# A decoder layer with routed experts: other search, other lists, other evictions

**Trace summary.** How to read it: one execution, slowest core, us unless ns; L and a number is a source line. 1 busy time by engine, 2 the same in 40 slices (tenths; PEclk the granted TensorE clock), 3 DMA queues, 4 the chain that set the end, 5 groups by cost and what they waited for, 6 DMA issues and landing times. The chain is left out here.

```text
span 1314.1 us, 22048 instructions
## 1 busy us (share of the span) xinstructions
PE 1137.6 (87%) x7592; PEld 677.8 (52%) x7592; DVE 1011.7 (77%) x2733; ACT 685.4 (52%) x1363; POOL 511.2 (39%) x712
## 2 busy tenths in 40 slices
PE   5589999999999999999999999999984116999994
PEld 2454555545555554444545454544333005988984
DVE  6588888888887889898989898988833884676651
ACT  6035555554545656666666666666760103566551
POOL 5556475574755443223232332411021013444432
PEclk9669999999998999999999999999997556999997
DMA  5551542534416435152524333243012303644422
GB/s 170 112 114 31 117 105 58 114 80 100 114 50 146 118 94 114 50 113 65 114 86 109 91 87 98 73 93 79 2 49 85 113 5 100 172 105 111 109 25 24
DMA packets 90480, 118.06 MB, mean 90 GB/s; under 512 B 13089, under 2 KB 60257, under 8 KB 90242
## 3 DMA queue, kind: packets, MB, share of 16 engines
q1 hardware_dynamic: 84226, 108.12, 32.2%
q0 software_dynamic: 6144, 8.52, 3.9%
HBM read 48.76 MB, written 16.91 MB: 50 GB/s over the span
## 5 line engine op out<-in xcount | busy, mean ns | idle before, releaser
L748 ACT ACTIVATE probs<-ps_st 128x512 f32<-128x512 f32 (+3 forms) x1024 | 476.3, 518 | 339.7 <-PE ps_st L589 335.7
L609 PE MATMUL ps_p<-kst,qst 63*128 63x512 f32 (+3 forms) x1024 | 384.1, 434 | 16.7 <-DVE mx L836 11.6
L589 PE MATMUL ps_st<-qst,kst 64*128 64x512 f32 (+3 forms) x1024 | 359.1, 418 | 8.6 <-ACT probs L748 7.5
L834 DVE TENSOR_REDUCE mx<-ps_p 128x1 f32<-128x512 f32 x512 | 322.3, 680 | 13.2 <-PE ps_p L609 11.8
L589 PEld LDWEIGHTS ps_st<-qst,kst 64*128 64x128 f32 x1024 | 164.8, 186 | 259.5 <-ACT probs L748 201.1
L570 PE MATMUL ps_o<-probs,vals 128*32 128x512 f32 (+3 forms) x2048 | 232.9, 527 | 13.8 <-POOL probs L480 13.8
L836 DVE CUSTOM_DVE_ANT_0 ps_p<-ps_p,tri 128x128 f32<-128x128 f32 (+3 forms) x512 | 237.6, 514 | 8.2 <-PE ps_p L609 7.1
L609 PEld LDWEIGHTS ps_p<-kst,qst 63*128 63x128 f32 x1024 | 171.5, 188 | 45.4 <-DVE mx L836 19.7
L427 POOL TENSOR_SCALAR lnw<-mv 128x4 f32<-128x4 f32 x24 | 4.8, 198 | 347.5 <-DVE mv L820 347.5
L480 POOL TENSOR_SCALAR_AFFINE_SELECT probs<-probs 128x512 f32<-128x512 f32 x128 | 79.2, 634 | 87.9 <-ACT probs L748 87.5
L1199 PE MATMUL moe_ps_y<-moe_w,moe_hid_h 128*128 128x256 f32 x512 | 94.6, 283 | 0.0
(11 more groups left out here) (204 smaller groups left out, 1872.0 us busy)
## 6 DMA issues: line engine op xcount, KB each, us to landing
qst<-qk_h SPq DMA_DIRECT2D x64, 256.0 KB, 4.7
kst<-qk_h SPq DMA_DIRECT2D x64, 256.0 KB, 5.0
qst<-qk_l SPq DMA_DIRECT2D x32, 256.0 KB, 5.5
kst<-qk_l SPq DMA_DIRECT2D x32, 256.0 KB, 5.1
moe_w1r<-in_w_dram SPq DMA_DIRECT2D x8, 1024.0 KB, 5.6
moe_w2r<-in_w_dram SPq DMA_DIRECT2D x8, 1024.0 KB, 8.9
xin<-in_x_dram SPq DMA_DIRECT2D x8, 512.0 KB, 4.5
xres<-in_x_dram SPq DMA_DIRECT2D x8, 512.0 KB, 3.9
```

The costliest lines, as they stand in the source:

```text
L589: last = nc.tensor.matmul(out, kst[rows, t % 2, pair, kt * P:(kt + 1) * P], qst[rows, t % 2, pair, lo:S], start=True, stop=not masked)
L609: last = nc.tensor.matmul(ps_p1[:, i % 3, 0:keys], qst[rows, t % 2, pair, qt * P:(qt + 1) * P], kst[rows, t % 2, pair, 0:keys], start=True ...
L748: nc.scalar.activation(probs[:, kt, j, 0:n], ps_st[:, i % 2, 0:n], ACT.Exp, scale=float(DH) ** -0.5).then_inc(exp_done, 1)
L834: nc.vector.tensor_reduce(mx[:, g % 2, at:at + 1], bank, AX.X, ALU.max).then_inc(max_done, 1)
```

**Starting point.**

- time, median of 3: 1317.51 us
- the profiled execution's own time: 1315.83 us
- its span: 1314.1 us
- TensorE busy: 1137.6 us (87%)
- VectorE busy: 1011.7 us (77%)
- ScalarE busy: 685.4 us (52%)
- GpSimd busy: 511.2 us (39%)
- mean granted TensorE clock: 0.936

**Computes.**

```python
x = x + attn(layernorm(x), ...)                    # causal, 16 heads of 16
q = layernorm(x) @ w_q.T + b_q; k = ctx @ w_k.T + b_k; v = ctx @ w_v.T + b_v
x = x + softmax(mask(q k / 4)) v @ w_o.T + b_o
scores = softmax(layernorm(x) @ router_w + router_b)      # 4096 x 8
G, idx = top_k(scores.T, 512)                             # per expert
h = relu(toks[idx] @ w1 + b1); eo = h @ w2 + b2           # per expert
y = zeros.at[idx].add(eo * G); x = x + y
```

**Change tried.** Scores. They are turned by TensorE first, so that a partition holds one expert's scores of one sixteenth of the tokens: a score tile of 128 x 2 x 128 and one candidate per partition in place of eight. A comparison then counts into `cnt` in the same instruction, and the loop is written out. The ranks come from scans along the free axis, started at sums over the partitions, and are turned back.

Lists. The token numbers go from 32 partitions to 128 by a product with a spreading matrix and two short VectorE operations in place of a DMA. VectorE begins splitting the first expert's weights only when the first gathers have been issued, and TensorE begins with half of them split.

Cross layer. ScalarE evicts the query projection (the mask's factor moves to GpSimd), the values and the transposed normed rows. The value bias leaves the values: its product with `w_o` is added to the output bias once, in a new step "bo".

```diff
+def by_scalar(s):
+    return s[0] == "xt3" or (s[0] in ("qk", "v") and is_cross(s[1]) and (s[0] == "v" or s[2] == 0))
...
+                        else:
+                            link(nc.gpsimd.tensor_tensor(out=src, in0=src, in1=some_key[:, :], op=ALU.mult))
...
+                    elif kind == "bo":
+                        for k in range(KT):
+                            last = nc.tensor.matmul(bank[:, 0:C], bv_wide[:, k, :], wo_raw[:, k * C:(k + 1) * C], ...)
...
+                    elif kind == "xt3":
+                        nc.scalar.activation(xnt[:, k, :], bank, ACT.Copy).then_inc(h_done, 1)
+                    elif kind == "v":
+                        act.wait_ge(pv_done, GROUPS * (t - 1))
+                        for i in range(2):
+                            last = nc.scalar.activation(out, bank[:, i * C:(i + 1) * C].rearrange(...), ACT.Copy)
+                    elif kind == "qk" and s[2] == 0:
+                        nc.scalar.activation(rope[:, r, :], bank, ACT.Identity, bias=bqk[:, side, r:r + 1]).then_inc(h_done, 1)
...
-                            nc.vector.scalar_tensor_tensor(out=rope[:, r, :], in0=bank, scalar=bqk[:, side, r:r + 1],
-                                                           in1=some_key[:, :], op0=ALU.add, op1=ALU.mult).then_inc(m_free, 1)
...
-                            if is_cross(t):
-                                last = nc.vector.tensor_tensor(out=out, in0=src, in1=bv[:, :].rearrange("p (h d) -> p h d", h=H), op=ALU.add)
...
-                        nc.vector.tensor_copy(xnt[:, s[2], :], bank).then_inc(m_free, 1)
...
-            def listed(e):
-                sp.wait_ge(id_ready, e + 1)
-                sp.dma_start(ids[:, e, :], id_tok[:, e, :]).then_inc(ids_moved, 16)
...
             gather(0)
+            pool.sem_inc(gathers_begun, 1)
             gather(1)
...
+            for h in range(2):
+                last = nc.tensor.transpose(ps_a[:, 0, h * P:(h + 1) * P], logits[:, h * NT // 2:(h + 1) * NT // 2, :]..., ident[:, :])
+            for k in range(BITS):
+                pe.wait_ge(cnt_ready, k + 1)
+                nc.tensor.matmul(ps_h[:, 0, 0:1], same[:, :], cnt[:, :], start=True, stop=True).then_inc(cnt_sum, 1)
...
-                after(nc.vector.tensor_tensor(out=ge[:, :, :], in0=score[:, :, :],
-                                              in1=cand[:, :].bitcast(F32).unsqueeze(2).to_broadcast([P, E_N, NT]), op=ALU.is_ge))
-                    nc.vector.tensor_reduce(cnt[:, :], ge[:, :, :], AX.X, ALU.add).then_inc(cnt_ready, 1)
...
+                    nc.vector.tensor_scalar(out=ge[:, :, :], in0=score[:, :, :], scalar1=cand[:, 0:1].bitcast(F32), scalar2=0.0,
+                                            op0=ALU.is_ge, op1=ALU.add, accum_out=cnt[:, :]).then_inc(cnt_ready, 1)
+                link(nc.vector.tensor_scalar(out=thr[:, :], in0=cand[:, :], scalar1=bit, scalar2=bit >> 1,
+                                             op0=ALU.bitwise_xor, op1=ALU.bitwise_or))
+                dve.wait_ge(cnt_sum, k + 1)
+                link(nc.vector.tensor_scalar(out=won[:, :], in0=ps_h[:, 0, 0:1], scalar1=float(CAP), scalar2=float(bit),
+                                             op0=ALU.is_ge, op1=ALU.mult))
+                link(nc.vector.tensor_tensor(out=cand[:, :], in0=thr[:, :], in1=won[:, :], op=ALU.bitwise_or))
...
+            def column_ids(e):
+                link(nc.vector.tensor_tensor(out=id_wide..., in0=ps_a[:, 0, 64:64 + LO]..., in1=quarter..., op=ALU.mult))
+                nc.vector.tensor_reduce(ids[:, e, :], id_wide..., AX.X, ALU.add).then_inc(ids_ready, 1)
...
-            for part_ in range(4):
-                low_w(0, part_)
+            dve.wait_ge(gathers_begun, 1)
+            for half in range(2):
+                low_w(0, half)
             for k in range(KT):
                 low_tokens(0, k)
+            for half in range(2, 4):
+                low_w(0, half)
```

More of the change, by code:

```diff
@@ L59, in high_first @@
 def high_first(s):
-    return s[0] in ("xt", "ot") or (s[0] == "qk" and is_cross(s[1]) and s[2] == 1)
+    return s[0] in ("xt", "ot") or (s[0] == "qk" and is_cross(s[1]) and s[2] == 1) or by_scalar(s)
+def by_scalar(s):
+    return s[0] == "xt3" or (s[0] in ("qk", "v") and is_cross(s[1]) and (s[0] == "v" or s[2] == 0))
 def program():
@@ L138 @@
 M = ordinals(STEPS, lambda s: s[0] in M_KINDS)
+BY_M = sorted(M, key=M.get)
 HI = ordinals(STEPS, high_first)
+FREED = ordinals(STEPS, lambda s: s[0] in M_KINDS and not by_scalar(s))
 PO = ordinals(STEPS, pooled)
@@ L243, in attention @@
         w_ready = sem("w_ready")
+        bv_spread = sem("bv_spread")
         stats_ready = sem("stats_ready")
@@ L282, in p1_tile, with evicted @@
             return n % 2, n // 2 % TT, n // 8
+        def evicted(engine, s):
+            if by_scalar(s):
+                engine.wait_ge(h_done, HI[s] + 1)
+            else:
+                engine.wait_ge(m_free, FREED[s] + 1)
         def m_bank(s):
@@ L466, in run @@
                         t, side, r = s[1:]
-                        pool.wait_ge(m_free, M[s] + 1)
+                        if is_cross(t):
+                            pool.wait_ge(h_done, HI[s] + 1)
+                        else:
+                            evicted(pool, s)
                         if t > 0:
@@ L780, in _ @@
             act.wait_ge(small_loaded, 80)
+            for k in range(KT):
+                last = nc.scalar.activation(bv_wide[:, k, :], half_neg[:, 0:1].to_broadcast([P, P]), ACT.Identity, bias=bv[:, k:k + 1], scale=0.0)
+            last.then_inc(bv_spread, 1)
             for s in STEPS[scores:]:
@@ L976, in mixture @@
         HI, LO = 32, 16
-        BITS, UNROLL = 30, 6
-        SC = E_N * NT
+        BITS = 30
         top = sb("top", [P, NT], F32)
         tot = sb("tot", [P, NT], F32)
[L981 to L994, removed]
+        score = sb("score", [P, 2, P], F32)
+        ge = sb("ge", [P, 2, P], BF16)
+        thr = sb("thr", [P, 1], I32)
+        cand = sb("cand", [P, 1], I32)
+        won = sb("won", [P, 1], I32)
+        cnt = sb("cnt", [P, 1], BF16)
+        above = sb("above", [P, 2, P], F32)
+        tied = sb("tied", [P, 2, P], F32)
+        sums = sb("sums", [P, 2, 2], BF16)
+        begins = sb("begins", [P, 2, 2], F32)
+        need = sb("need", [P, 1], F32)
+        up_above = sb("up_above", [P, 2, P], F32)
+        up_tied = sb("up_tied", [P, 2, P], F32)
+        picked = sb("picked", [P, 2, P], F32)
+        rank = sb("rank", [P, 2, P], F32)
         place = sb("place", [P, E_N, NT], I32)
@@ L997, in mixture @@
         place_lo = sb("place_lo", [P, E_N, NT], I32)
-        ones = sb("ones", [P, P], BF16)
+        one = sb("one", [P, P], F32)
         before = sb("before", [P, P], BF16)
+        own_row = sb("own_row", [P, E_N], BF16)
+        same = sb("same", [P, P], BF16)
+        same_before = sb("same_before", [P, P], BF16)
+        spread = sb("spread", [HI, P], F32)
+        quarter = sb("quarter", [P, 4], F32)
         iota = sb("iota", [P, HI], I32)
@@ L1036, in mixture @@
         cnt_sum = sem("cnt_sum")
-        pre_in = sem("pre_in")
-        pre_out = sem("pre_out")
+        score_turned = sem("score_turned")
+        sums_ready = sem("sums_ready")
+        begins_ready = sem("begins_ready")
+        rank_ready = sem("rank_ready")
+        place_turned = sem("place_turned")
         hot_ready = sem("hot_ready")
@@ L1092, in _ @@
             for op in (
-                lambda: nc.gpsimd.memset(ones[:, :], 1.0),
+                lambda: nc.gpsimd.memset(one[:, :], 1.0),
                 lambda: nc.gpsimd.memset(before[:, :], 1.0),
@@ L1139, in _ @@
         def _(pe):
-            pe.wait_ge(consts, 1)
[L1142 to L1153, removed]
+            pe.wait_ge(scored, 1)
+            for h in range(2):
+                last = nc.tensor.transpose(ps_a[:, 0, h * P:(h + 1) * P], logits[:, h * NT // 2:(h + 1) * NT // 2, :].rearrange("p t e -> p (t e)"), ident[:, :])
+            last.then_inc(score_turned, 1)
+            for k in range(BITS):
+                pe.wait_ge(cnt_ready, k + 1)
+                nc.tensor.matmul(ps_h[:, 0, 0:1], same[:, :], cnt[:, :], start=True, stop=True).then_inc(cnt_sum, 1)
+            pe.wait_ge(sums_ready, 1)
+            nc.tensor.matmul(ps_h[:, 1, 0:4], same_before[:, :], sums[:, :, :].rearrange("p k h -> p (k h)"), start=True, stop=False)
+            for k in range(2):
+                nc.tensor.matmul(ps_h[:, 1, 2 * k + 1:2 * k + 2], same[:, :], sums[:, k, 0:1], start=False, stop=(k == 1))
+            for h in range(2):
+                last = nc.tensor.matmul(ps_h[:, 0, 0:1], same[:, :], sums[:, 0, h:h + 1], start=(h == 0), stop=(h == 1))
+            last.then_inc(begins_ready, 1)
+            pe.wait_ge(rank_ready, 1)
+            for h in range(2):
+                last = nc.tensor.transpose(ps_a[:, 1, h * P:(h + 1) * P], rank[:, h, :], ident[:, :])
+            last.then_inc(place_turned, 1)
+            pe.wait_ge(consts, 1)
```

(103 more changed lines are left out.)

93 lines of the change are left out of this document (58 added, 35 removed).

**After the run.** New time over old: 0.985, so faster.

The changed kernel takes 1297.51 us (median of 4 runs, 1295.27 to 1300.23), the kernel before 1317.83 in the runs beside it: a ratio of 0.985, 95% interval 0.9824 to 0.9876, so 16 to 23 us faster. The forecast was 1296 us, inside 1288 to 1304.

The account below looks back on a forecast made before the run. Between attention and experts a serial VectorE, TensorE and GpSimd chain was taken to bound, in the cross layer busy TensorE; 14 - 1 + 0.8 + 1.3 + 3 + 3 = 21 us gained, so 1296 us, range 1288 to 1304.

Parts of the forecast that it names:

- The search: 30-step search between attention and experts: one counting comparison replaces comparison and reduction, 1.63 to about 1.17 us a step, gain 14 us.
- Turning the scores first: Before the search: turning the scores through TensorE costs 1 us.
- The ranks: After the search: 7.8 us become about 7 with half-size flag passes and scans, four plain passes, two transposes; gain 0.8 us.
- The lists without a DMA trip: Expert's token list: small product and two short VectorE operations, about 0.7 us, replace the 2.04 us DMA trip; gain 1.3 us.
- The gathers: Second gather, 5.07 us while VectorE split weights: the split now waits for the first gathers; gain 3 of 4 us.
- The cross layer: VectorE gives up about 4.6 us of evictions per turn, but TensorE is busy 63.01 of 64 us; gain 3 us over eight turns.
- The way to the other side: Cross layer: ScalarE's evictions delay exponentials some 5 us per turn; 40 us lost against 18 gained, 1339 us; chance of slower 0.03.

**Why the prediction was right, and where its terms were not.**

The total was right: 21 us forecast, 20.3 us in the spans, and its largest term carried it. That it is so close is partly luck: by the stretches of the profile three terms were forecast too high (the search by 2.0 us, the cross layer by 1.4, the lists by 2.4) and three too low (the gathers by 4.0, the ranks by 0.5, the turning by 0.4). **The main cause of the gain is the search: 48.99 us became 36.99, and 9.5 of these 12 us come from counting inside the comparison.** With the count taken out into a VectorE instruction of its own, on the same turned scores, the kernel took 1306.87 us instead of 1297.51 and the search 46.47. Turning the scores is what allows it, since with one expert per partition a single running count suffices, and the candidate is one number per partition.

Term by term:

- *The search, 14 us.* It gave 12.0: a step of 1.23 us where 1.17 was forecast. The forecast started from 1.63 us, an average that holds the gaps of the old loop; it put 0.45 us in place of a comparison and a reduction of 0.85 and took off 0.06 for the gaps. The gaps did go: inside the loop a step lasted 1.56 us, and only the four steps that end a round of six lasted 2.02 to 2.07. From the start of the comparison to the start of TensorE's product it is now 0.54 us for 0.93, about as much less as was forecast, although the two parts were mis-sized (the counting comparison 0.48 us and not 0.31, its read 0.09 and not 0.14). What was lacking is behind the product: VectorE takes up its result 0.30 us after the product's start, for 0.23 before, and over 30 steps that is the missing 2 us. With the count taken out again it was also 0.30; its reason was not looked for. Of the 2.5 us that are not the count, about 2 are the four gaps; this is read from the traces, and no run has the written-out loop alone.
- *Turning the scores first, a cost of 1 us.* It cost 0.57.
- *The ranks, a gain of 0.8 us.* They gave 1.3.
- *The lists without a DMA trip, a gain of 1.3 us.* Beside the new order of the weight split this was a loss, by the stretches of the profile. The first gather starts only 0.79 us sooner: from the token numbers to the list on 128 partitions it takes 1.1 us, where 0.7 was put. And the products that spread the later experts' lists stand in TensorE's stream, six of them, in a part where it is always busy. Each costs 0.51 us, 0.32 of its own and 0.19 by which the products behind it last longer. The experts' part grew from 216.45 to 218.29 us. With all lists by DMA again, and nothing else, that part took 215.84 us and the stretches from the first list on 1.1 us less; the whole took 1293.55 us, whose interval overlaps that of the changed kernel. The forecast looked only at the first list, where TensorE is idle, and not at the six that follow, where it is the bottleneck. With the weight split back in its old place, however, the product was the better way: 1295.24 us with it and 1300.71 with the DMA, by the gathers below.
- *The gathers, a gain of 3 us.* They gave 7.0, and not by the reason named, that VectorE's weight split (four operations that write the low parts of the first expert's weights) now waits for them. With the split put back ahead of the token halves and its wait taken out, and nothing else, the stretch from the first gather to the first transpose was 7.02 us (7.21 in the changed kernel) and the time 1295.24 us. With the lists by DMA as well it was 14.34 us, that of the kernel before (14.24). The wait held VectorE back in no trace: the split starts as long after the first gather with it as without, 4.3 us with the lists by product and 1.36 and 1.35 with the lists by DMA. Two collisions made the 14 us. In the old kernel VectorE came to the split 0.4 us before the second gather, which was then held, about 4 us; and as soon as the split was done, the third expert's weights (2 MB) were loaded beside the gathered rows, whose last landing took 6 us. Holding that load until the rows had landed gave 2.76 us for the landing, and 3.2 of the 7 us. Either part of the change alone avoids both, to within 0.5 us: the new place of the split (7.73 us for the stretch) or the lists by product (7.02). With the lists by product VectorE has two products to wait for and to work on, and comes to the split 11.79 us after the ranks are done for 9.43, when four gathers are written. With the new order only half of the split stands before the token halves: a gather is held for 1.86 us, and the weights come after the landing. The forecast read the row of the long gather and not the DMA row behind it.
- *The cross layer, 3 us.* The kernel before with the new attention part alone took 1313.48 us for 1316.68, 2 to 5 us less. The reason held in the main: VectorE lost 3.7 us of work per turn (4.6 were put), TensorE stayed busy for 63 of 64 us, and a turn became 0.7 us shorter. By that rate 8 turns give 5 us; the profiled executions of the kernel before and the changed one differ by 1.6 at the experts' start, where the same code varies by 1.5 us and once by 8. The 0.7 us show mainly at the products that wait for the row maxima, which points at VectorE's maxima coming earlier; no run isolated it.
- *The way to the other side,* exponentials delayed by ScalarE's evictions for up to 40 us: with the new attention part alone TensorE's waits for them grew from 2.8 to 4.4 us over 400 us of the layer.

On the held gather: it lasted 5.07 us where its neighbours took 0.95, and ended 0.8 to 0.9 us after the last split operation. The Trainium skill, "SBUF — State Buffer", section "Who interferes with whom", says that a VectorE instruction with two SBUF inputs contends with a GpSimd instruction that reads SBUF, and that the order of issue decides which of the two is blocked. The traces agree in this: gathers that began just before a split operation took 0.95 us, and those that began 0.1 to 0.4 us after one were held (1.86, 1.96, 5.07 and 5.26 us). The same section infers that `tensor_tensor` does not stop GpSimd from writing descriptors; here four such instructions in a row held a gather that GpSimd issues for 4 us, and the measurement decides; whether its read of the list or its writing was held, no run shows.

**What to carry to other kernels.**

In a serial search, count what stands between two rounds, and fold the count into the comparison by a layout with one answer per partition; price such a step from inside the loop, with the loop's gaps kept apart, and include the hand-over from engine to engine. A helper product is free only where TensorE is idle: price every instance of it, not the first, and what it does to the products behind it. Whether a wait in the program holds anything back is read from the trace: compare the start with the wait and without. When a long row vanishes, read the rows behind it too, since one shift can avoid two collisions at once, and undo the parts together as well as one by one, because two remedies for one collision each look worthless alone.

**What the runs showed of the hardware.**

- A comparison with a count (`TENSOR_SCALAR_CACHE_REDUCE`, 128x256 f32 to bf16) took 0.48 us and its read 0.09; without the count 0.35. The groups of VectorE's instructions in the changed kernel, 1013 to 1051 us, and then with the count apart, 1013 to 1060 us (busy us, mean ns, idle before):

```profile
L1357 DVE TENSOR_SCALAR_CACHE_REDUCE moe_ge<-moe_score,moe_cand 128x256 bf16<-128x256 f32 x30 | 14.4, 479 | 1.1
...
L1357 DVE DVE_READ_ACCUMULATOR moe_ge<-moe_score,moe_cand 128x1 bf16 x30 | 2.6, 85 | 0.0
```

```profile
L1356 DVE TENSOR_SCALAR moe_ge<-moe_score,moe_cand 128x256 bf16<-128x256 f32 x30 | 10.6, 353 | 1.1
```

- Candidates one column wide cost about as much as eight columns: 0.16 us for 0.17.
- A semaphore that GpSimd's program increments behind four gathers let VectorE go before the second of them showed in the trace (split at 1066.02 us, second gather at 1066.20, with the lists by DMA).
- A spreading product of two passes (32x128 by 16 columns, f32) between TensorE's large products took 0.32 us, and the six products behind it 1.58 us for 1.39.
- How long a gather is held was not a matter of one split instruction alone. With four of them in a row it waited for all (5.07 and 5.26 us); with two it took 1.86 and 1.96 us and went on after the first. What decides between these was not tried.
